# A vision-tower layer: values spread by transfers and a mask written by ScalarE, from the third group on

### Which function is being tuned?

```python
h = patches(x) @ W.T + b + pos_emb
n = layernorm(h)                        # per head of 16: n_h
q = rms_norm(W_UQ @ W_DQ @ n_h)         # q also gets W_QR @ q, 64 more dims
k, v = W_UKV @ W_DKV @ n_h              # k normalised, and W_KR @ n_h, 64 more dims
attn = softmax(q @ k.T * 16 ** -0.5 + triu(-inf))
h = h + W_O @ (attn @ v)
n = layernorm(h)
u = sigmoid(n @ Wu + bu); kk = clip(ceil(4 * u), 1, 4)
y[e] = relu(n @ W1[e] + b1[e]) @ W2[e] + b2[e]
h = h + sum(where(kk >= i, u / i, 0) * y[(s + i - 1) % 4] for i in 1..4)   # s: token's place
```

### Which lines change?

From group 2 on the values are written into `vs` by four transfers of 32 partitions each instead of four multiplications on GpSimd or ScalarE; only the 32 partitions concerned are written. From group 2 on the mask product of TensorE is gone: ScalarE, having taken the queries out of the bank, writes the f32 mask into it, and the score products add to that. `keys` transposes through a matmul with `start` at the first chunk alone. The order of every engine is made anew; `keys` is all on VectorE now, and `values` of groups 2 to 7 has left ScalarE and GpSimd. Of the orders, the first lines are shown.

```diff
+MASK_FROM = 2
+
+SPREAD_FROM = 2
...
 SP_ORDER = """
-w.0-5 x.4 w.6-7 x.5 w.8 x.6 w.9 x.7 w.10-11 b2 w.12-47
+w.0-4 x.4 w.5 x.5 w.6-7 x.6 w.8-9 x.7 w.10-11 b2 w.12-17 v.2 w.18-19 v.3 w.20-21 v.4-5 w.22-32 v.6-7 w.33-47
...
 PE_ORDER = """
-patch.0.0-5 setup patch.1.0-1 setupv patch.1.2-5 hnt.0 patch.2.0-1 proj.0 patch.2.2 hnt.1 patch.2.3-4 proj.1
-patch.2.5 patch.3.0 keys.0 patch.3.1-5 scores.0 patch.4.0 keys.1 patch.4.1-5 probs.0 patch.5.0 hnt.2 patch.5.1-3
-hnt.3 scores.1 context.0 patch.5.4-5 probs.1 patch.6.0-3 context.1 x2t.0 patch.6.4-5 patch.7.0-4 proj.2 x2t.1
-patch.7.5 up.0.0 proj.3 up.0.1-2 keys.2 up.0.3-4 hnt.4 scores.2 up.0.5-6 keys.3 up.0.7 down.0.0 up.1.0 down.0.1
...
+patch.0.0-5 setup patch.1.0-2 hnt.0 patch.1.3 setupv patch.1.4-5 patch.2.0-1 proj.0 patch.2.2-5 hnt.1 patch.3.0-2
+proj.1 patch.3.3 keys.0 patch.3.4 hnt.2 patch.3.5 patch.4.0-3 scores.0 patch.4.4 keys.1 patch.4.5 patch.5.0-2
+probs.0 patch.5.3-4 scores.1 context.0 patch.5.5 patch.6.0-2 probs.1 patch.6.3-5 context.1 hnt.3 patch.7.0 proj.2
+patch.7.1-2 x2t.0 patch.7.3-5 x2t.1 proj.3 up.0.0-3 keys.2 up.0.4-5 keys.3 up.0.6 scores.2 up.0.7 down.0.0 scores.3
...
 ACT_ORDER = """
-hi.0.0-2 hnt.0 squares.0 hnt.1 root.0 squares.1 hi.0.3 hi.1.0 root.1 queries.0 values.1 hi.1.1-2 exp.0 queries.1
-keys.1 hnt.2 probs.0 hi.1.3 hi.2.0 exp.1 hi.2.1-2 probs.1 hi.2.3 hi.3.0 hnt.3 hi.3.1 x2t.0 hi.3.2 sigmoid.0
...
+hnt.0 squares.0 values.0 hnt.1 root.0 hi.1.0-1 squares.1 values.1 root.1 queries.0 hnt.2 exp.0 queries.1 probs.0
+hi.2.2-3 exp.1 probs.1 hnt.3 squares.2 x2t.0 root.2 x2t.1 squares.3 hidden.0.0-1 root.3 hidden.0.2-3 queries.2
...
 DVE_ORDER = """
-position resid.0 stats.0 norm.0 setupv setupw resid.1 stats.1 norm.1 values.0 sums.0 normqk.0 values.1 sums.1
-resid.2 keys.0 normqk.1 resid.3 softmax.0 stats.2-3 norm.2 resid.4 stats.4 norm.3 softmax.1 context.0 resid.5
-logits.0 x2.0 lo.2.0 context.1 logits.1 resid.6 x2t.0 x2.1 norm.4 route.0 conditions.0 lo.2.1 values.2 sums.2 x2t.1
...
+position resid.0 stats.0 setupv norm.0 setupw resid.1 stats.1 lo.0.0 values.0 norm.1 sums.0 resid.2 stats.2 normqk.0
+values.1 norm.2 sums.1 keys.0 normqk.1 resid.3 softmax.0 stats.3 keys.1 resid.4 lo.1.3 stats.4 softmax.1 context.0
+norm.3 resid.5-6 context.1 x2.0 values.2 sums.2 x2t.0 x2.1 resid.7 stats.5 x2t.1 stats.6 values.3 sums.3 normqk.2
...
 POOL_ORDER = """
-power.0 lo.0.0-2 power.1 values.0 lo.0.3 lo.1.0-1 power.2 lo.1.2 power.3-4 lo.1.3 power2.0-1 values.2-3 lo.3.0-3
-power.5-7 power2.2-3 values.5 lo.4.0-2 power2.4 lo.4.3 power2.5 hi.5.0-3 hi.6.0-2 values.6-7 hi.6.3 hi.7.0-3
...
+power.0 hi.0.0-1 power.1 lo.0.1 hi.0.2-3 lo.0.2 power.2 lo.0.3 lo.1.0-1 hi.1.2 lo.1.2 hi.1.3 power.3 hi.2.0-1 lo.2.0
+power.4 hi.3.0 lo.2.1 power2.0 lo.2.2-3 power2.1 hi.3.1-2 lo.3.0-1 power.5-6 hi.3.3 power.7 lo.3.3 power2.2-3
...
@@ -246,9 +250,10 @@
         residual_ready, stats_ready, std_ready = sem("residual_ready"), sem("stats_ready"), sem("std_ready")
         hn_ready, hnt_ready = sem("hn_ready"), sem("hnt_ready")
         sq_ready, vt_ready, v_ready = sem("sq_ready"), sem("vt_ready"), sem("v_ready")
+        v_spread = [sem(f"v_spread{i}") for i in range(2)]
         ssq_ready, rms_ready, qk_ready = sem("ssq_ready"), sem("rms_ready"), sem("qk_ready")
         kn_ready = sem("kn_ready")
-        qs_ready, ks_ready = sem("qs_ready"), sem("ks_ready")
+        q_taken, qs_ready, ks_ready = sem("q_taken"), sem("qs_ready"), sem("ks_ready")
         s_ready, p_ready, pt_ready = sem("s_ready"), sem("p_ready"), sem("pt_ready")
         stats2_ready, std2_ready, x2_ready = sem("stats2_ready"), sem("std2_ready"), sem("x2_ready")
         x2th_ready, x2tl_ready = sem("x2th_ready"), sem("x2tl_ready")
@@ -261,6 +266,13 @@
         wide_ready = sem("wide_ready")
         scratch_ready = sem("scratch_ready")
         dve_chain, pool_chain = sem("dve_chain"), sem("pool_chain")
+
+        def wait_values(eng, g):
+
+            if g < SPREAD_FROM:
+                eng.wait_ge(v_ready, g + 1)
+            else:
+                eng.wait_ge(v_spread[g % 2], 64 * ((g - SPREAD_FROM) // 2 + 1))
 
         def wslots(m):
 
@@ -328,6 +340,15 @@
                     sp.dma_start(dst.rearrange("p (c f) -> p c f", c=2),
                                  w2[e][2 * q * P:2 * (q + 1) * P, :].rearrange("(c p) f -> p c f", p=P)
                                  ).then_inc(ld_raw[i % RAW], 16)
+
+            def spread_values(g):
+                sp.wait_ge(vt_ready, g + 1)
+                sp.wait_ge(ctx_done, g - 1)
+
+                for n in range(4):
+                    rows = slice(32 * n, 32 * (n + 1))
+                    sp.dma_start(vs[rows, g % 2, :, :, :, n, 0:HD].rearrange("p c j h d -> p (c j h) d"),
+                                 vt[rows, g % 2, :, :].rearrange("p c (x d) -> p (c x) d", d=HD)).then_inc(v_spread[g % 2], 16)
 
             def load_b2():
                 sp.dma_start(b2_sb[:, :, :].rearrange("p e d -> p (e d)"), b2).then_inc(ld_b2, 16)
@@ -347,6 +368,8 @@
                     load_x(*at)
                 elif kind == "w":
                     load_w(*at)
+                elif kind == "v":
+                    spread_values(*at)
                 elif kind == "b2":
                     load_b2()
             for n, (_, groups, _) in enumerate(UNITS):
@@ -429,7 +452,8 @@
                               start=c == 0, stop=False, is_transpose=True, skip_group_check=True)
                 mm(keys_t(g), wbd[:, 2, :], hnt[:, g % 4, :, :].rearrange("p c t -> p (c t)"), False, True, False)
                 for c in range(NC_):
-                    r = pe.transpose(main_bank(g)[:, c * P:(c + 1) * P], normed[:, g % 4, c * P:(c + 1) * P], ident)
+                    r = pe.matmul(main_bank(g)[:, c * P:(c + 1) * P], normed[:, g % 4, c * P:(c + 1) * P], ident,
+                                  start=c == 0, stop=True, is_transpose=True, skip_group_check=True)
                 r.then_inc(qkt_done, 1)
 
             def scores(g):
@@ -437,7 +461,9 @@
                     pe.wait_ge(mask_ready, 1)
                 pe.wait_ge(qs_ready, g + 1)
                 pe.wait_ge(ks_ready, g + 1)
-                mm(main_bank(g)[:, 0:D], ident_b[:, :], causal_b[:, :].unsqueeze(1).to_broadcast([P, 2 * GI, T]), True, False, False)
+                if g < MASK_FROM:
+                    mm(main_bank(g)[:, 0:D], ident_b[:, :], causal_b[:, :].unsqueeze(1).to_broadcast([P, 2 * GI, T]), True, False,
+                       False)
                 sc = main_bank(g)[:, 0:D].rearrange("p (c h i k) -> p c h i k", c=NC_, h=4, i=2)
                 for c in range(NC_):
                     for i in range(2):
@@ -456,7 +482,7 @@
 
             def context(g):
                 pe.wait_ge(pt_ready, g + 1)
-                pe.wait_ge(v_ready, g + 1)
+                wait_values(pe, g)
                 cx = main_bank(g)[:, 0:H * (HD + 1)].rearrange("p (c h i d) -> p c h i d", c=NC_, h=4, i=2)
                 for c in range(NC_):
                     for i in range(2):
@@ -577,7 +603,14 @@
                 q = main_bank(g)[:, 0:D].rearrange("p (c b q) -> p c b q", c=NC_, b=GI)
                 for i in range(2):
                     r = act.activation(qs[:, g % 2, :, :, i, :], q, ACT.Copy, scale=kp("par")[:, i:i + 1])
-                r.then_inc(qs_ready, 1)
+                if g < MASK_FROM:
+                    r.then_inc(qs_ready, 1)
+                else:
+                    r.then_inc(q_taken, 1)
+
+                    act.wait_ge(q_taken, g - MASK_FROM + 1)
+                    act.activation(main_bank(g)[:, 0:D].rearrange("p (a k) -> p a k", k=T),
+                                   kp("causal").unsqueeze(1).to_broadcast([P, 2 * GI, T]), ACT.Copy).then_inc(qs_ready, 1)
 
             def values(g):
                 act.wait_ge(vt_ready, g + 1)
@@ -798,7 +831,7 @@
             def values(g):
                 dve.wait_ge(proj_done, g + 1)
                 if g >= 2:
-                    dve.wait_ge(v_ready, g - 1)
+                    wait_values(dve, g - 2)
                 dve.transpose(vt[:, g % 2, :, :], side_bank(g)[:, 0:D].rearrange("p (c t) -> p c t", c=NC_)).then_inc(vt_ready, 1)
 
             def norm_qk(g):
```

More of the change, by code:

```diff
@@ new lines @@
+probs.0 patch.5.3-4 scores.1 context.0 patch.5.5 patch.6.0-2 probs.1 patch.6.3-5 context.1 hnt.3 patch.7.0 proj.2
+patch.7.1-2 x2t.0 patch.7.3-5 x2t.1 proj.3 up.0.0-3 keys.2 up.0.4-5 keys.3 up.0.6 scores.2 up.0.7 down.0.0 scores.3
+up.1.0 down.0.1 up.1.1 probs.2 down.0.2 up.1.2 context.2 probs.3 hnt.4 down.0.3 up.1.3 down.0.4 context.3 up.1.4
+down.0.5 up.1.5 down.0.6 x2t.2 up.1.6 x2t.3 down.0.7 up.1.7 down.1.0 proj.4 hnt.5 up.2.0 down.1.1 proj.5 up.2.1
+down.1.2 up.2.2 down.1.3 up.2.3 keys.4 down.1.4 up.2.4 keys.5 down.1.5 up.2.5 down.1.6 hnt.6 up.2.6 down.1.7 hnt.7
@@ new lines @@
+up.2.7 down.2.0 up.3.0 down.2.1 scores.4-5 up.3.1 down.2.2 up.3.2 down.2.3 probs.4-5 up.3.3 down.2.4 context.4-5
```

(40 more changed lines are left out.)

### Where does the old version spend its time?

One profiled execution on the slowest core, in us unless ns is written; L12 is line 12 of the kernel. 1 busy time (PEld: TensorE's weight loads), 2 busy tenths in 40 slices (PEclk: granted clock), 3 DMA queues, 4 the chain that ended last, 5 costly groups with the idle time before them and its releaser, 6 DMA issues.

```text
span 252.2 us, 5282 instructions
## 1 busy us (share of the span) xinstructions
PE 245.6 (97%) x2056; PEld 221.5 (88%) x2056; DVE 163.6 (65%) x386; ACT 150.0 (59%) x298; POOL 85.4 (34%) x92
## 2 busy tenths in 40 slices
PE   8979998999999999999999999999999999999995
PEld 7768886999999999888888999889998999899995
DVE  0559799998886558998738779959234422922521
ACT  2447986896688986678693555444547454745400
POOL 3288625774141507686402000005004990000000
DMA  7993722132000131261500000003200450000011
GB/s 243 378 321 132 270 62 69 44 127 86 0 3 3 47 82 44 85 206 40 166 7 0 4 0 1 3 0 96 73 0 26 144 166 0 3 0 0 3 43 42
DMA packets 13464, 19.02 MB, mean 75 GB/s; under 512 B 1136, under 2 KB 8960, under 8 KB 13440
## 3 DMA queue, kind: packets, MB, share of 16 engines
q1 hardware_dynamic: 13440, 18.69, 22.7%
HBM read 17.64 MB, written 1.05 MB: 74 GB/s over the span
## 4 chain that ended last, share of the span: by engine, by line
PE 88%; DVE 3%; DMA 2%; SPq 2%; POOL 2%; ACT 1%; issue 1%; POOLq 0%; DVEq 0%; ACTq 0%
PE psum L366 84%; DMA raw<-w 2%; POOL w1l L719 2%; ACT w1h L625 1%; PE psum L406 1%; PE psum L454 1%; PE psum L428 1%; PE psum L432 1%; PE psum L472 1%; SPq L314 1%; SPq L336 0%; DVE nk L787 0%; DVE w1l L898 0%; SPq L343 0%; DVE x2t_l L859 0%
## 5 line engine op out<-in xcount | busy, mean ns | idle before, releaser
L637 ACT ACTIVATE hid_h<-psum,keep_sb 128x512 fp32r<-128x512 f32 (+1 forms) x80 | 48.5, 606 | 64.2 <-PE psum L366 59.2
L903 DVE TENSOR_TENSOR hid_l<-hid,hid_h 128x512 fp32r<-128x512 f32 (+1 forms) x80 | 49.9, 636 | 51.1 <-ACT hid L638 50.9
L366 PE MATMUL psum<-w2h,hid_h 128*128 128x256 f32 x256 | 73.3, 286 | 0.0
L366 PE MATMUL psum<-w2h,hid_l 128*128 128x256 f32 x256 | 72.4, 283 | 0.0
L366 PE MATMUL psum<-w2l,hid_h 128*128 128x256 f32 x256 | 72.4, 283 | 0.0
L366 PE MATMUL psum<-x2t_h,w1h 128*128 128x512 f32 (+1 forms) x160 | 57.3, 358 | 1.2 <-DVE x2t_l L859 1.2
L366 PE MATMUL psum<-x2t_l,w1h 128*128 128x512 f32 (+1 forms) x160 | 56.0, 350 | 0.0
L366 PE MATMUL psum<-x2t_h,w1l 128*128 128x512 f32 (+1 forms) x160 | 55.5, 347 | 0.0
L366 PEld LDWEIGHTS psum<-w2h,hid_h 128*128 128x128 f32 x256 | 48.9, 191 | 2.4
L366 PEld LDWEIGHTS psum<-w2l,hid_h 128*128 128x128 f32 x256 | 48.9, 191 | 1.7
L366 PEld LDWEIGHTS psum<-w2h,hid_l 128*128 128x128 f32 x256 | 48.9, 191 | 0.0
(11 more groups left out here) (95 smaller groups left out, 306.3 us busy)
## 6 DMA issues: line engine op xcount, KB each, us to landing
raw<-w SPq DMA_DIRECT2D x48, 256.0 KB, 2.9
xt<-x_t SPq DMA_DIRECT2D x6, 384.0 KB, 4.4
head_sb<-head_t SPq DMA_DIRECT2D x3, 384.0 KB, 3.6
out<-acc SPq DMA_DIRECT2D x8, 128.0 KB, 2.1
b_sb<-b_rows SPq DMA_DIRECT2D x1, 512.0 KB, 4.6
head_sb<-x_t SPq DMA_DIRECT2D x1, 384.0 KB, 7.4
hid<-first SPq DMA_DIRECT2D x1, 256.0 KB, 4.7
keep_sb<-keep SPq DMA_DIRECT2D x1, 170.5 KB, 5.0
```

The source lines that it names most:

```text
L366: return pe.matmul(o, a, b, start=first, stop=last, skip_group_check=not group)
L637: act.activation(hid_h[:, fc, 0:width], ps, ACT.Relu, bias=b1)
L903: dve.tensor_tensor(hid_l[:, fc, 0:width], hid[:, k % HR, 0:width], hid_h[:, fc, 0:width].bitcast(F32), ALU.subtract).then_inc(hidl_ready, 1)
```

### How long did it take before?

| | before |
|---|---|
| time, median of 3 (lowest to highest), us | 254.39 (254.23 to 254.67) |
| profiled execution: its own time / its span, us | 254.25 / 252.2 |
| TensorE (PE) busy | 245.6 us, 97% |
| VectorE (DVE) busy | 163.6 us, 65% |
| ScalarE (ACT) busy | 150.0 us, 59% |
| GpSimd (POOL) busy | 85.4 us, 34% |
| of GpSimd's: `vs` from `vt` (L699), 24 instructions | 23.6 us |
| chain that ended last | PE 88%, DVE 3%, DMA 2%, SP queue 2%, POOL 2% |
| granted TensorE clock | 1.0 |

### What was expected?

TensorE, busy 97% of the span, was taken to bound the kernel. The sum was 254.4 - 1.0 (mask products) - 1.3 (first wait) + 0.3 (new waits) = 252.4 us, range 250.8 to 254.5 us.

### Faster or slower?

The kernel now needs 1.0% less time.

The changed kernel takes 251.80 us (median of 4 runs, 251.64 to 252.47) against 254.53 us for the kernel before beside it: ratio 0.9899, 95% interval 0.9884 to 0.9915, so 1.0% or 2.7 us faster. The forecast was 252.4 us. The profiled execution has a span of 249.9 us against 252.2.

What follows compares the result with a forecast made beforehand.

Steps and rivals of the forecast that it cites:

- the step that the transfers are hidden: Four transfers a group replace multiplications; group 2's values, transposed at 40.99 and read at 57.35, leave some 16 us for them.
- The term for the first wait: TensorE's 1.5 us wait for group 1's normalised input: about 1.3 us back, as GpSimd's reciprocal root moves ahead of every low part.
- the term for the mask: Six mask products leave TensorE, 0.21 us a slot, 1.3 us in all; counted as 1.0 us, allowing for a fill.
- the step that GpSimd's spreading lies off the path: The 23.6 us that spreading the values costs GpSimd was taken to lie off the path through TensorE.
- The second wait: TensorE's 1.2 us ahead of the first expert product, behind the context of group 1, whose chain stays as long: nothing counted.
- new ones: Small new waits of TensorE, counted as 0.3 us added.

### Why was the prediction right, and which of its steps were wrong?

The forecast was 252.4 us (250.8 to 254.5); measured were 251.80 us, and 252.03 us in a second measurement. Direction and size were right. Of the steps behind them, the one that the transfers are hidden held. The term for the first wait held in size and not in its reason, the term for the mask held in TensorE's slots and not in the total, and the step that GpSimd's spreading lies off the path failed. So the close total is in part luck.

**The main cause.** The gain is made in the first 42 us: there the new order is 1.8 us of TensorE work ahead, of 2.4 us at the last matmul. The lead comes from the order, of TensorE and of VectorE together: up to there neither new part has touched TensorE's work, since the first mask product that is gone stood at 48.69 us in the kernel before and group 2's values were read at 57.35. The freed GpSimd keeps the lead later on. With only the transposes of group 1's input put back three patch pieces earlier, the new kernel takes 254.14 us, 2.1 us more, and is level with the kernel before. With the new mask, the transfers and the new form of the transposes in `keys`, but the old orders, it takes 254.37 us, ratio 1.0002. With the patch work drawn forward in the old kernel and VectorE's list left nearly as it was, it takes 255.12 us, since VectorE, with no idle time around 41 us, becomes the one that is waited for, for 1.6 us at a place where the kernel before waits 1.2 us. The new VectorE list has the routing and the logits behind that stretch, and a low part of the weights there has gone to GpSimd. The new orders with both old parts, the mask product and the spreading by GpSimd, were not run, so how much of the gain the orders alone would keep behind 42 us stays open.

**Mask products: 1.0 us was forecast for six of them.** Their slots do cost TensorE 1.2 us in the new order: lined up with the changed kernel, a kernel with the mask products back falls behind by that much after 43 us. In the old order six slots are worth only 0.7 us, 0.12 us each, because the first score product takes the rest of the 0.21 us itself; the forecast allowed for that, at too little. They are worth more in the new order because two of the six would part score products that follow each other at once, at 0.33 us each. As a whole the kernel with the mask products back takes 252.43 us against 251.80 and 252.03 us, 0.4 to 0.6 us more; in its one profiled execution the front ran faster, with an addition on VectorE of 0.47 us where the two profiles of the changed kernel have 1.45 and 1.47. The term held in TensorE's slots and not in the total.

**The first wait: 1.3 us was forecast to come back, because the reciprocal root on GpSimd would come earlier.** The size held: 1.47 us became 0.24 us. The reason given did not carry it. The root starts at 14.94 instead of 16.69, but the transposes start only 0.43 us earlier (17.32 against 17.75). The root itself took 0.93 us instead of 0.56, VectorE first transposed values, and the normalisation behind it took 1.36 us instead of 0.41. The wait is short because three more patch pieces stand in front of the transposes; with those behind them again it is 1.50 us. Timeline of the changed kernel:

```profile
14.94 0.93 POOL L723 TENSOR_TENSOR rstd<-rstd,keep_sb 128x1 f32<-128x1 f32 x1 [1.30 <-DVE rstd L810]
15.39 0.45 DVE L835 STREAM_TRANSPOSE vt<-psum 128x256 f32<-128x256 f32 x1
15.85 1.27 POOL L752 TENSOR_TENSOR w1l<-raw,w1h 128x512 fp32r<-128x512 f32 x1
15.91 1.36 DVE L820 TENSOR_SCALAR nk<-acc,mv,rstd 128x256 f32<-128x256 f32 x1
```

The normalisation (L820) starts 0.06 us after a low part on GpSimd (L752) and ends 0.15 us after it. In the kernel before the same instruction ran with no GpSimd work of that kind beside it.

**The second wait and new ones: nothing was to come back, and 0.3 us of new waits.** The 1.18 us ahead of the first expert product became 0.54 us at 38 us, and new waits of 0.89 us (at 106 us, the low part of group 4's transposed input, behind a low part of the hidden values and one of the weights on VectorE) and 0.21 us came: 0.5 us net, against 0.3 forecast. Small, and in the right direction.

**"The spreading lies off that path."** This step failed. With the values multiplied out by GpSimd again, in the new order, the kernel takes 254.08 us, 2.0 us more than the changed one; 1.5 us of that are two places where TensorE is held up by keys that VectorE made late. At the first, two low parts on VectorE ahead of the keys took 2.08 us instead of 0.97 us, with GpSimd's own low parts moved beside them; at the second, VectorE had waited 2.22 us for a cast of GpSimd. The price holds for the places in GpSimd's list that the spreading was given there; others were not tried. GpSimd was busy only 34% of the time before and 41% in that kernel, and VectorE's list still hung on it. The transfers, on the other hand, were hidden as forecast in the new order: 2.1 us each to landing, and no wait of TensorE names them. In the old order one does, of 0.2 us.

The single steps add up to more than the whole: 2.1 us for one piece of order, 2.0 us for the spreading, 0.4 us for the mask, of 2.3 to 2.7 us. They are not independent, and the forecast's sum took them as terms of their own; the three patch pieces ahead of the transposes, which the measured gain hangs on most, are no term of it.

### What carries over to other kernels?

A wait in a fixed order is closed either by an earlier input or by other work in front of it; which of the two a change does is read from the start times of the waiter in both traces, and the one that works has to be paid for by the engine that comes next: look whether that engine has idle time where the work will now be wanted. An engine that is busy a third of the time can still be on the path when another engine's list has one of its results in the middle. And a freed slot on the bounding engine is worth its distance to the next slot, less the part that the next instruction needs anyway (0.21 us read, 0.12 us got, in the old order), and more where it parts products that would follow each other at once (0.33 us got).

### What did the runs show of the hardware?

- Some VectorE instructions beside GpSimd's two-input low parts (1.3 us each) are blocked, not slowed: the same addition of two SBUF tiles took 0.47 or 1.45 us and the same normalisation 0.41 or 1.36 us, ending 0.3 and 0.15 us after the GpSimd instruction. An instruction that reads PSUM took 0.42 us beside the same low parts, as long as alone. The blocking changed a wait of TensorE by 0.5 us between two kernels whose lists were the same up to there.
- Transfers in pieces of 64 bytes within SBUF, 32 KB each, landed after 2.1 us, as did the 128 KB stores of whole rows to HBM (2.1 us). The Trainium skill, "DMA: Bandwidth & Descriptors", section "Why small descriptors are slow (HBM only)", says that transfers from SBUF to SBUF do not suffer that penalty. The trace agrees as far as it goes, for 32 KB.
- The first 8 us of TensorE differ from execution to execution, with the same program: the setup products behind the first patch started between 7.54 and 8.66 us in the five profiles whose lists agree up to there. In the latest of the five the first six of eleven distances between the patch products are 0.39 to 0.43 us and the rest 0.22 us, half the pace, as at half the clock; in the earliest only the first distance is longer than 0.22 us. So 1.1 us of a difference between two profiles can be there before their programs differ. The earliest and the latest (the changed kernel, and the kernel with the values spread by GpSimd again):

```profile
4.76 2.85 PE L389 MATMUL psum<-head_sb 128*128 128x256 f32 x12
4.75 3.98 PE L389 MATMUL psum<-head_sb 128*128 128x256 f32 x12
```

- A bf16 mask product ahead of the score products of one group, behind products of another kind, cost 0.11 to 0.14 us; between the score products of two groups it cost 0.33 us.
